# A graph network on one core: GpSimd takes a subtraction of the GCN sums and the clearing of the buckets, and relation tables lose two columns

### Which function is being tuned?

```python
# part 1 (GCN), h = relu(layernorm(x)):
transformed = node_features @ kernel
messages = edge_vals[:, None] * transformed[edge_col]
aggregated = segment_sum(messages, edge_row, num_segments=N_NODES)
return relu(aggregated + bias)
...
# part 4 (relational convolution), twice, 65 relations:
msg = x[src]
agg = segment_sum(msg, seg, num_segments=n * r).reshape(n, r, d)   # seg = dst * r + edge_type
mean = agg / maximum(cnt, 1.0)
out = einsum('nrd,rdk->nk', mean, W_r)
return out + x @ W_root + b
```

### Which lines change?

Five things, in the order of the program:

- The bucket array is cleared by GpSimd's queue. `clear_buckets` issues 8 DMAs in `prepare` (only after the seven arrays and x have landed), 10 in `begin`, 30 in `bucket_places`. Never more than two are in flight: DMA n waits for DMA n-2. ACT issues none.
- x is loaded in `prepare` into a tile that lives through `begin`; `begin` only stores it. The five conversions in `prepare` write over their own input.
- In `sum_gcn` GpSimd makes the third part, ACT makes four matrices (KA = 4) and DVE four. DVE's turn is now ones(c+1), first_rest(c+2), add(c).
- A node's row in the relation table has 65 entries. The root and residual products go to an SBUF tile `g.own` straight from the bank; so group 8 takes two ACT copies. Nothing is loaded back in `after_relational`.
- Typed tables are made for OWN_TILES = 98 tiles instead of 100. The attention phases free their tiles before the relational ones begin.

```diff
+def clear_buckets(nc, g, pool, first, last):
+    rows = g.bucket.rearrange("(p w) f -> p (w f)", p=P)
+    for n in range(first, last):
+        if n >= 2:
+            pool.wait_ge(g.zeroed[n % 2], 16 * (n // 2))
+        nc.gpsimd.dma_start(rows[:, n * ZERO:(n + 1) * ZERO], g.zero[:, :]).then_inc(g.zeroed[n % 2], 16)
...
-KA = 5
+KA = 4
...
-            @block.scalar
-            def _(act):
-                act.wait_ge(padded, 6)
-                flat = g.bucket.rearrange("(p w) f -> p (w f)", p=P)
-                for n in range(CLEARS):
-                    act.dma_start(flat[:, n * ZERO:(n + 1) * ZERO], g.zero[:, :]).then_inc(g.zeroed, 16)
...
+                pool.wait_ge(padded, 7)
+                pool.wait_ge(rows_in, 7 * 16)
+                pool.wait_ge(x_in, 32)
+                clear_buckets(nc, g, pool, 0, 8)
...
-                rounds(dve, [(first_rest, 1), (ones, 1), (third_part, 1), (add, 0)], BCHUNKS)
+                rounds(dve, [(ones, 1), (first_rest, 2), (add, 0)], BCHUNKS)
+
+            @block.gpsimd
+            def _(pool):
+                pool.sem_inc(part2, START)
+
+                def third_part(c, q, i):
+                    pool.wait_ge(rest0, ready(c))
+                    pool.wait_ge(summed, free2(c))
+                    alone(pool, mark_o)
+                    nc.gpsimd.tensor_tensor(last_part[:, q % 2], rest[:, q % 2], upper(rest[:, q % 2]), ALU.subtract
+                                            ).then_inc(part2, 1)
+                rounds(pool, [(third_part, 0)], BCHUNKS)
...
-        res = ph.sb("res", [P, 2, RT * D])
+        res = ph.sb("res", [P, 2, R * D])
...
+                    move(res[:, s, r * D:R * D], banks[q % 6][:, 0:D])
+                    move(g.own[:, ds(t, 1), :].rearrange("p o d -> p (o d)"), banks[q % 6][:, D:m * D]
+                         ).then_inc((even, odd)[parity], 1)
...
-                pairs(sp, store, NT)
+                pairs(sp, store, OWN_TILES)
...
-                sp.dma_start(own[:, :, :], nodes_view(g.typed.rearrange("(n r) d -> n (r d)", r=RT), slice(R * D, RT * D))
-                             ).then_inc(loaded, 16)
```

More of the change, by code:

```diff
@@ L210, in prepare @@
         raw = [ph.sb(f"raw{n}", [P, EB, P], I32 if n < 5 else F32) for n in range(7)]
-        rows = [ph.sb(f"rows{n}", [P, EB, P]) for n in range(5)]
+        rows = [raw[n][:, :, :].bitcast(F32) for n in range(5)]
         begins = g.node[:, :, :].rearrange("p t d -> p (t d)")[:, EB * P:2 * EB * P].rearrange("p (g e) -> p g e", e=P)
@@ L271, in _ @@
                                  ).then_inc(rows_in, 16)
+                sp.wait_ge(padded, 7)
+                full, rest = N // P, N % P
+                sp.dma_start(g.x_all[:, 0:full, :], g.x[0:full * P, :].rearrange("(t p) d -> p t d", p=P)).then_inc(x_in, 16)
+                sp.dma_start(g.x_all[0:rest, full, :], g.x[full * P:N, :]).then_inc(x_in, 16)
                 sp.wait_ge(stored, 1)
@@ L831, in _ @@
                 prime(pool, ph, g, landed)
-                pool.wait_ge(g.zeroed, 16 * CLEARS)
+                for s in range(2):
+                    pool.wait_ge(g.zeroed[s], 16 * (CLEARS // 2))
                 def send(c, q, i):
@@ L1087, in _ @@
                 v = nc.vector
-                for q in (members, rest0, part2, added):
+                for q in (members, rest0, added):
                     dve.sem_inc(q, START)
@@ L1104, in ones @@
                     last.then_inc(members, 1)
[L1106 to L1109, removed]
                 def add(c, q, i):
@@ L2098, in typed_tables @@
         groups = [(q, q // 2 * 8 + q % 2 * 32, 8, q % 2, q // 2 * 512) for q in range(8)] + [(8, R - 1, 3, 0, 32 * D)]
-        rows = g.typed.rearrange("(n r) d -> n (r d)", r=RT)
+        rows = g.typed.rearrange("(n r) d -> n (r d)", r=R)
         n_even, n_odd = 5, 4
@@ L2409, in _ @@
                 chain = Chain(dve, step)
-                dve.wait_ge(loaded, 16 * (4 if last else 3))
+                dve.wait_ge(loaded, 16 * (3 if last else 2))
                 chain(v.tensor_tensor(h, h, own[:, :, 0:D], ALU.add))
@@ L2464, in gnn_kernel @@
             g.base = own.sb("base", [1, ET], I32)
-            g.zero, g.zeroed = own.sb("zero", [P, ZERO]), own.sem("zeroed")
-            prepare(nc, g)
-            begin(nc, g)
+            g.zero, g.zeroed = own.sb("zero", [P, ZERO]), own.sems("zeroed0 zeroed1")
+            with Phase(nc, "whole") as whole:
+                g.x_all = whole.sb("x_all", [P, NT, D])
+                prepare(nc, g)
+                begin(nc, g)
             project(nc, g, "gcn_in", w["L0_gnn_kernel"], split=g.gcn_table16, split_cols=slice(0, D))
@@ L2486, in gnn_kernel @@
             again = own.sem("again")
[L2488 to L2505, removed]
@@ L2513, in gnn_kernel @@
+            g.typed_at, g.own = own.sb("typed_at", [P, 2, ET]), own.sb("own", [P, NT, 2 * D])
             typed_index(nc, g)
```

72 lines of the change are left out of this document (45 added, 27 removed).

### What did one profiled run look like?

The page is one execution under the profiler, slowest core; times in us unless marked ns, Lnnn a source line. Parts: engine busy times, 40 slices in busy tenths (PEclk is TensorE's granted clock), DMA queues, the critical chain, the costliest instruction groups (busy, mean ns, idle before and its releaser), DMA issues. The chain is left out here.

```text
span 18654.4 us, 354278 instructions
## 1 busy us (share of the span) xinstructions
PE 12203.1 (65%) x79434; PEld 9406.9 (50%) x79435; DVE 12936.0 (69%) x30593; ACT 7253.8 (39%) x19156; POOL 11319.3 (61%) x11773
## 2 busy tenths in 40 slices
PE   3434436499996577776777767777777776843333
PEld 2322224366664466664666656665456665533332
DVE  4877768777776788887888878887555555543334
ACT  0111118455554466654666546665321111410000
POOL 0477770177774477774777657776047776057775
PEclk9999999977776565555655555565886666965555
DMA  5233334333334222223222222223752223931112
GB/s 190 69 94 94 94 86 111 93 103 102 103 102 81 59 58 58 58 54 57 58 58 58 57 54 58 58 58 62 325 188 53 53 53 59 375 118 26 26 26 47
DMA packets 1461776, 1649.61 MB, mean 88 GB/s; under 512 B 964011, under 2 KB 1068475, under 8 KB 1429565
## 3 DMA queue, kind: packets, MB, share of 16 engines
q1 hardware_dynamic: 1050273, 1054.17, 19.2%
q0 software_dynamic: 404480, 528.97, 14.4%
q10 hardware_dynamic: 6912, 65.18, 0.8%
HBM read 1028.36 MB, written 623.09 MB: 89 GB/s over the span
## 5 line engine op out<-in xcount | busy, mean ns | idle before, releaser
L1791 POOL DMA_INDIRECT gat_from_src<-gat_src_dram,gat_src_at x4992 | 4813.9, 964 | 2261.2 <-issue 1520.4
L2231 POOL DMA_INDIRECT rel_from_src<-typed_dram,rel_src_at x3328 | 3168.3, 952 | 2386.1 <-ACT rel_src_at L2245 1374.4
L2361 PE MATMUL rel_ps_sum<-all_node,rel_msg 128*64 128x128 f32 x6656 | 1518.8, 404 | 1667.6 <-DVEq L2323 1638.4
L1337 POOL DMA_INDIRECT all_node<-hyp_dst_dram,hyp_src_at x1768 | 1716.3, 971 | 1419.8 <-ACT hyp_src_at L1355 900.2
L2008 PE MATMUL gat_ps_sum<-all_node,gat_msg 128*80 128x128 f32 x9984 | 2267.7, 420 | 42.3 <-DVE gat_msg L1904 7.6
L2361 PEld LDWEIGHTS rel_ps_sum<-all_node,rel_msg 128*64 128x64 f32 x6656 | 1214.7, 211 | 1920.1 <-DVEq L2323 1490.9
L2008 PEld LDWEIGHTS gat_ps_sum<-all_node,gat_msg 128*80 128x80 f32 x9984 | 2057.5, 252 | 102.6 <-issue 43.0
L839 POOL DMA_INDIRECT bucket_dram<-all_node,order_index x1664 | 1614.4, 970 | 531.3 <-issue 506.4
L1952 DVE TENSOR_TENSOR gat_sums<-gat_sums,gat_ps_sum 80x128 f32 x4992 | 1390.5, 279 | 380.9 <-DVE gat_sums L1952 212.4
L1914 DVE TENSOR_TENSOR_SCAN gat_ps_log<-gat_masks,gat_top,gat_ps_log 8x1024 f32<-8x1024 bf16 x624 | 1461.8, 2343 | 227.1 <-DVE gat_sums L1952 218.4
L1986 PE MATMUL gat_ps_log<-all_ident,gat_leaky 128*8 128x128 f32 x4992 | 1072.0, 388 | 719.8 <-DVE gat_leaky L1899 719.8
(11 more groups left out here) (450 smaller groups left out, 26609.9 us busy)
## 6 DMA issues: line engine op xcount, KB each, us to landing
typed_dram<-typed_res SPq DMA_DIRECT2D x200, 2144.0 KB
gat_relrow<-in_rows_dram SPq DMA_DIRECT2D x624, 256.0 KB
all_node<-gcn_table_dram SPq DMA_DIRECT2D x1664, 48.0 KB
gat_from_src<-gat_src_dram,gat_src_at POOLq DMA_INDIRECT x4992
bucket_dram<-by_dst_zero ACTq DMA_DIRECT2D x48, 1326.0 KB
gsum_rec<-bucket_dram SPq DMA_DIRECT2D x221, 288.0 KB, 2.8
all_node<-lo_rows_dram SPq DMA_DIRECT2D x221, 256.0 KB
rel_table<-inv_count_dram SPq DMA_DIRECT2D x1664, 32.5 KB
```

The costliest lines, as they stand in the source:

```text
L1337: nc.gpsimd.indirect_dma_start(from_dst[:, q, k, :], None, g.hyp_dst[:, :], bass.IndirectOffsetOnAxis(ap=src_at[:, q, k:k + 1], axis=0)).t ...
L1791: nc.gpsimd.indirect_dma_start(from_src[:, q, k, :], None, g.gat_src[:, :], bass.IndirectOffsetOnAxis(ap=src_at[:, q, k:k + 1], axis=0)).t ...
L2231: nc.gpsimd.indirect_dma_start(from_src[:, q, k, :], None, g.typed[:, :], bass.IndirectOffsetOnAxis(ap=src_at[:, q, k:k + 1], axis=0)).the ...
L2361: last = nc.tensor.matmul(ps_sum[0:D, k, :], msg[:, q % 2, k, :], member[:, q, k, :], start=True, stop=True)
```

### How long did it take before?

| | us |
|---|---|
| median of 3 runs | 18669.26 |
| lowest, highest | 18641.42, 18669.32 |
| the profiled execution, its own time | 18656.17 |
| its span | 18654.4 |

### What did the forecast say?

Bounds: array loads behind clears in `prepare`, ACT, DVE and PE close together in the GCN sums, stores in the typed tables, loads in `rel_end`. -145 - 9 + 56 - 48 - 42 + 1 = -187 gave 18469, written 18475; range 18380 to 18530.

### Did it help?

Run time went down by 1.0%.

The changed kernel takes 18469.35 us (median of four runs, 18467.93 to 18470.02), the kernel before 18666.64: ratio 0.9897, 95% interval 0.988 to 0.9914. The forecast was 18475, and 18469 from the sum. The profiled execution spans 18467.6 us against 18654.4, 186.8 less; the sum said 187.

The account below looks back on a forecast made before the run.

Parts of the forecast that it names:

- Prepare and begin: First two stages: no wait behind clears, x loaded early; -145 in `prepare` and -9 in `begin`.
- GCN sums: `sum_gcn`: DVE's compares wait for GpSimd's subtraction, a 2.64 us chain against 2.39; +56, from -23 to +102.
- P: GCN sums: duration of GpSimd's subtraction of 512 elements, taken as 1.2 us; 0.98 for two streams, 1.41 for three.
- Typed tables: Relation table stages: stores stay the bound, 5.139 us a tile instead of 5.297, 98 tiles; -48 (-30 to -54).
- rel_end: Ends of both relational layers: DVE waits less for loads, -21 each, together -42.
- Untouched code: Stages that the diff leaves alone: no change in time, 0.
- the chance of faster: Whole kernel: faster than before 0.95, same 0.03, slower 0.02.
- No exclusion: GCN sums: rival that compares run freely beside GpSimd, part gives -23; about 18390 us, chance 0.24.
- the front gives less: `prepare` and `begin`: rival that slower clears and starved small transfers end them 30 to 50 us later; 18500 to 18520, chance 0.11.
- slower: GCN sums: rival that GpSimd's subtraction takes over 2.06 us, kernel slower than before; 18711 at 2.3, chance 0.02.
- doesn't do what it says: `prepare`: rival that the arrays wait for copies or padding, not clears; 18610 us, chance 0.03.

Follow-up runs that it names:

- +5.6 alone: The kernel before with only the GCN sums changed (GpSimd makes the third part, ACT and DVE four matrices each): 18699.23 us, ratio 1.0025.
- the control: The kernel before, run once more unchanged: 18652.18 us, ratio 0.9999.
- the three parts alone: The kernel before with one part each: GCN sums 18699.23 us; front (clears, x load, conversions) 18498.61; tables of 65 entries with own sums in SBUF 18558.9.

### Why the prediction came out right, and where it was wrong

*Prepare and begin* (-154, measured -156.9): right by its steps. Arrays at 46.4 for 48; DVE into `begin` at 99.1 for 99; the stall at SP 8.5 us for 9. The clears came slower than the windows of before suggested (3.4 to 5.8 us apart, for 1.36 MB at 422 GB/s, 3.2 us). It cost nothing: the last was issued at 301.4 us, and the first scatter comes at 483.0.

*GCN sums* (+56, measured +9.2, +5.6 alone): the mechanism was right and stood against the change, the term was mis-sized. The chain is 0.68 subtraction, 0.29 hand-over, 1.04 GpSimd, 0.05, and 0.41 to the next subtraction: 2.47 in this chunk, 2.43 on average, for a forecast of 0.69 + 0.1 + 1.2 + 0.65 = 2.64. Two terms failed. P was 1.04, near the lower end of 0.98 that two streams give, where I had gone between two and three. And the four compares were charged in full behind GpSimd's end, though the first has been issued and ends with it: 0.05 + 0.41 = 0.46 for 0.65. The hand-over went the other way. 0.21 us too much in a step is 46 us in 221 chunks. One sign came otherwise than forecast: the first compare does not start when GpSimd's operation ends, it starts in its place behind the add (3008.02) and is held until then.

The Trainium skill's "SBUF — State Buffer" ("Who interferes with whom") was the rule that spoke against this part, and the traces bear it out as far as they go: 221 compares ending 47 to 51 ns behind GpSimd's operation. It does not leave all f32 operations free: beside VectorE's subtraction, which reads two inputs from SBUF, GpSimd's operation took up to 1.33 us instead of 1.04, and beside the add, which reads one input from SBUF and one from PSUM, it did not.

*Typed tables* (-48, measured -49.4) and *rel_end* (-42, measured -41.9): right by their steps. The store stayed the bound with ScalarE's added copy in front of it.

*Untouched code* (0, measured +57.9, of it 47 against the control): this is the step that failed altogether. "Nothing" was written for every stage that the diff leaves alone, on the ground that its instructions stay as they are. They do, but in the median GpSimd's 1664 indirect stores took 1 ns more and its 10088 gathers 4. With that and the right size of the sums the total is the same by chance; either error alone would have put the median at about 18420 or 18530.

The range and the chance of faster were right. *No exclusion* (18390) fell by the 221 compares, *the front gives less* by 149.0 us at `gcn_in`, *slower* by P = 1.04, *doesn't do what it says* by the arrays at 46.4.

### What carries over to other kernels?

Work handed to GpSimd held VectorE's bfloat16 compares wherever the two met; find out which of VectorE's operations lie beside it. Here the f32 add with one input in PSUM was free beside it, while the f32 subtraction with both inputs in SBUF lengthened GpSimd's work. And do not move it by a wait that lengthens a loop through a third engine. Handing over a step that fitted on VectorE lost 9 us here where the engines' sums promised 23. And where thousands of equal instructions of 950 ns lead, compare their median in ns between the traces before a difference of 0.3% is laid to the edit: the three parts alone, and a control, told this.

### What did the runs show of the hardware that I had not expected?

GpSimd's indirect DMA instructions have a duration that belongs to the whole program: 944, 952 or 956 ns in the median for the same gather, 958 or 967 for the same store, and in each eighth of the ordering stage the same. The cause is open.

GpSimd's subtraction is slowed by VectorE's: 1041 ns on average beside the add and the compares, 1253 where it lies partly beside the subtraction, and longer the more it shares with it.

The clock column of a window can show 1.00 where nothing was recorded. The windows over the GCN sums of the control (length, busy of PE, PEld, DVE, ACT, POOL, clock, DMA share, GB/s) and of the kernel before:

```profile
2877.00:3397.00 520.00, 429.16 (x5441) 304.67 (x5439) 506.00 (x1305) 508.24 (x1520) 0.00 (x0) 0.50 0.44 123
```

```profile
2880.00:3400.00 520.00, 429.28 (x5440) 304.60 (x5438) 506.69 (x1305) 508.67 (x1522) 0.00 (x0) 1.00 0.44 123
```

It is one program, and the stage took 525.3 us in the first and 525.4 in the second. In the second the first record of the clock lies at 3575 us, in the first at 225. The product matmul (128x64, bfloat16) tells more than the column: 242 ns in the median in the sums of the kernel before, 241 in the control's at 0.50, and in the hyperbolic part of the kernel before 242 at 0.50 (1.2 GHz) and 192 at 1.00 (2.4 GHz). So TensorE very likely ran at 1.2 GHz in both, and these two executions do not show what the other level would be worth in the sums.

```profile
L1139 PE MATMUL gsum_ps_sum<-gsum_last_part,gsum_member x1768: 241/242/242, 2878.8 to 3405.3; 128*128 128x64 bf16 x197
...
L1620 PE MATMUL hyp_ps_sum<-hyp_last_part,hyp_member x1768: 190/192/242, 3685.0 to 5956.4; 128*128 128x64 bf16 x197
```
